# Weighed values of an attention kernel divided by VectorE through 32x32 squares instead of turns on TensorE

## What was changed

The weighed values of each block of eight heads are taken from `ps_o` by a VectorE transpose in squares of 32x32 (`turn_weighed`), into `ps_d[0]` or, where that bank is in use by the network of stage 1 or by the last unit, into `sums`. In such a square the sum of the probabilities is a column beside the 16 values, so VectorE takes the reciprocal, multiplies into `ps_d[1]`, and transposes in squares again (`divide`). The order of the features that results is taken up on the host, in the rows of the output weights and the bias of the values (`turned`). The turns of the sums and the context on TensorE and the copies of the sums on ScalarE are gone for all units but the last. `take_ctx` and `project_out` come in one slot for all stages. ScalarE's sign change of a joint (`turn_joint` of the second block) moves from slot 9 to 8. In the fill the query copies of the second block go before the joints, and the warming matmuls go from 34 to 70 in one step with 14 more in the next.

```diff
-    "pe_turn_sums": (3, 3), "dve_normalise": (3, 3), "pe_turn_ctx": (6, 5, 5), "act_take_ctx": (6, 5, 5),
-    "pe_project_out": ((7, 7), (6, 6), (6, 6)), "dve_residual": (8, 7), "dve_norm": 7, "pool_rstd": 9,
+    "dve_turn_weighed": (12, 1), "dve_divide": (0, 5), "act_take_ctx": 6,
+    "pe_project_out": (7, 7), "dve_residual": 8, "dve_norm": 8, "pool_rstd": 9,
...
-    "pe_weigh": (8, 0), "act_take_sums": (9, 1),
+    "pe_weigh": (8, 0), 
...
-    "act_k_first": (13, 4), "act_turn_joint": (2, 9), ...
+    "act_k_first": (13, 4), "act_turn_joint": (2, 8), ...
...
-WARM_FIRST, WARM_BETWEEN = 60, 34
+WARM_FIRST, WARM_BETWEEN, WARM_LAST = 60, 70, 14
...
+def in_sbuf(unit):
+    return unit.stage == 1 or unit.u_min == 2 * BATCH
...
-                    if a.u_min > 0:
-                        copy_joints(a, 0)
-                    copy_stacks(a, 1)
                     if a.u_min == 0:
-                        copy_joints(a, 0)
+                        copy_stacks(a, 1, "q")
+                    copy_joints(a, 0)
+                    copy_stacks(a, 1, "k" if a.u_min == 0 else "qk")
...
-            def turn_sums(d, q):
...
-                for g in range(GROUPS):
-                    last = nc.tensor.transpose(ps_d[q][:, g * P:(g + 1) * P], sums[:, g, q * P:(q + 1) * P], ident[:])
...
-            def turn_ctx(d):
...
-                        last = nc.tensor.transpose(ps_d[0][:, f * TOKENS + q * P:f * TOKENS + (q + 1) * P],
-                                                   ctx_tok[:, q, f * P:(f + 1) * P], ident[:])
...
                             keep_running(WARM_BETWEEN)
+                        else:
+                            keep_running(WARM_LAST)
...
-            def normalise(d, q):
...
+            def weighed_at(unit, j):
+                return sums[:, 0:2].rearrange("p s q -> p (s q)") if j == 0 and in_sbuf(unit) else ps_d[0][:]
+
+            def turn_weighed(c, j):
+                reached(dve, pv_mm, c, BLOCKS, j + 1)
+                if j == 0:
+                    reached(dve, normed, c, BLOCKS, BLOCKS, back=1)
+                else:
+                    reached(dve, normed, c, BLOCKS, 1)
+                    reached(dve, d_done, c, 1, 1, back=1)
+                nc.vector.transpose(weighed_at(c, j), ps_o[:]).then_inc(sums_out, 1)
+
+            def divide(d, j):
+                reached(dve, sums_out, d, BLOCKS, j + 1)
+                of = weighed_at(d, j).rearrange("p (g c f) -> p g c f", g=2, f=32)
+                by = rcp[:, j].rearrange("p (g c) -> p g c", g=2)
+                nc.vector.reciprocal(by, of[:, :, :, HEAD]).then_inc(rcp_set, 1)
+                reached(dve, d_done, d, 1, 1, back=1)
+                reached(dve, rcp_set, d, BLOCKS, j + 1)
+                divided = ps_d[1][:, j * TOKENS:(j + 1) * TOKENS]
+                nc.vector.tensor_tensor(divided.rearrange("p (c g f) -> p g c f", g=2, f=HEAD), of[:, :, :, 0:HEAD],
+                                        by[:, :, :, None].broadcast_to([P, 2, TOKENS // 32, HEAD]), ALU.mult).then_inc(normed, 1)
+                reached(dve, normed, d, BLOCKS, j + 1)
+                reached(dve, ctx_out, d, HALVES, j + 1, back=1)
+                nc.vector.transpose(sums[:, 2 + j], divided).then_inc(ctx_turned, 1)
...
-            def take_sums(c, half):
...
             def take_ctx(d):
-                reached(act, ctx_turned, d, 1, 1)
                 reached(act, o_mm, d, 1, 1, back=1)
+                reached(act, d_done, d, 1, 1, back=1)
                 for f in range(HALVES):
-                    nc.scalar.activation(ctx_feat[:, f], ps_d[0][:, f * TOKENS:(f + 1) * TOKENS], ACT.Identity,
+                    reached(act, ctx_turned, d, HALVES, f + 1)
+                    nc.scalar.activation(ctx_feat[:, f], sums[:, 2 + f], ACT.Identity,
                                          bias=col(d.stage, "v")[:, f:f + 1]).then_inc(ctx_out, 1)
```

More of the change, by code:

```diff
@@ L56 @@
     "act_max_hi": (8, 0), "dve_max_lo": (9, 1), "pe_turn_max": (10, 3), "act_take_max": (10, 3),
-    "pe_weigh": (8, 0), "act_take_sums": (9, 1),
+    "pe_weigh": (8, 0),
     "pool_bias": 1, "pool_hand_over": 14, "pool_bias_t": 14, "pe_count": 3, "dve_some": 3,
     "pe_q": (4, 4), "dve_take_q": 4, "act_part_q": 5, "pool_lo_q": 6, "pe_k": (5, 5), "act_take_k": 6, "act_part_k": (7, 6, 6), "pool_lo_k": 8,
-    "pe_fill_v": (4, 5), "act_load_ffn": 14, "pe_last_residual": 9, "pe_last_sums": 12, "dve_last_normalise": 12, "pe_last_ctx": 13, "pe_last_weigh": 12,
-    "act_k_first": (13, 4), "act_turn_joint": (2, 9), "pe_v": ((12, 14), (12, 13), (12, 14)), "act_take_v": 1, "act_x_hi": 14, "pool_x_lo": 14,
+    "pe_fill_v": (4, 5), "act_load_ffn": 14, "act_last_sums": 9, "pe_last_residual": 9, "pe_last_sums": 12, "dve_last_normalise": 12, "pe_last_ctx": 13, "pe_last_weigh": 12,
+    "act_k_first": (13, 4), "act_turn_joint": (2, 8), "pe_v": ((12, 14), (12, 13), (12, 14)), "act_take_v": 1, "act_x_hi": 14, "pool_x_lo": 14,
 }
 FFN_STEP = 6
-WARM_FIRST, WARM_BETWEEN = 60, 34
+WARM_FIRST, WARM_BETWEEN, WARM_LAST = 60, 70, 14
 SCALE = HEAD ** -0.5
@@ L134, in work @@
                 has_stage = ahead in STAGED and 0 <= u < UNITS
-                out.append((u // BATCH if has_stage else 0 <= u < UNITS, u >= 2))
+                out.append((u // BATCH if has_stage else 0 <= u < UNITS, u >= 2, ahead == -2 and u == 2 * BATCH))
         return out
@@ L308, in build @@
         m_turned, s_mm, t_mm, pv_mm = sem("m_turned"), sem("s_mm"), sem("t_mm"), sem("pv_mm")
-        sums_turned, ctx_turned, o_mm = sem("sums_turned"), sem("ctx_turned"), sem("o_mm")
+        ctx_turned, o_mm = sem("ctx_turned"), sem("o_mm")
         hid_mm, ffn_mm = sem("hid_mm"), sem("ffn_mm")
@@ L380, in load_mask, with copy_stacks @@
                                  ).then_inc(mask_ready[e.p], 16)
-            def copy_stacks(a, j):
+            def copy_stacks(a, j, which="qk"):
                 reached(sp, t_mm, a, HEADS, BLOCK_SLOTS * (j + 1), back=2)
@@ L387, in copy_stacks @@
                                                           (k_parts, k_second, 0, (0, 2), k_hi), (k_parts, k_second, 1, (1,), k_lo)):
+                    if (parts is q_parts) != ("q" in which) and which != "qk":
+                        continue
                     reached(sp, done, a, 1, 1)
@@ L616, in weigh_values @@
                 last.then_inc(pv_mm if groups[-1] == 1 else last_pv, 1)
-            def turn_sums(d, q):
-                if q == 0:
-                    reached(pe, sums_out, d, 2, 2)
-                    reached(pe, d_done, d, 1, 1, back=1)
-                for g in range(GROUPS):
-                    last = nc.tensor.transpose(ps_d[q][:, g * P:(g + 1) * P], sums[:, g, q * P:(q + 1) * P], ident[:])
-                last.then_inc(sums_turned, 1)
-            def turn_ctx(d):
-                reached(pe, normed, d, 2, 2)
-                for f in range(HALVES):
-                    for q in range(HALVES):
-                        last = nc.tensor.transpose(ps_d[0][:, f * TOKENS + q * P:f * TOKENS + (q + 1) * P],
-                                                   ctx_tok[:, q, f * P:(f + 1) * P], ident[:])
-                last.then_inc(ctx_turned, 1)
             def project_out(d, m):
@@ L637, in project_out @@
                     reached(pe, ctx_out, d, HALVES, HALVES)
+                    reached(pe, d_done, d, 1, 1, back=1)
                 w_out = wo[d.stage]
@@ L754, in step @@
                             project_v(a, m)
-                    if d.valid and k == AT["pe_turn_ctx"][d.stage]:
-                        turn_ctx(d)
                     if a.valid and not filling and k == AT["pe_count"]:
@@ L761, in step @@
                             turn_max(of, j, a)
-                    for q in range(HALVES):
-                        if d.valid and k == AT["pe_turn_sums"][q]:
-                            turn_sums(d, q)
                     for m in range(HALVES):
@@ L789, in step @@
                     for m in range(HALVES):
-                        if d.valid and k == AT["pe_project_out"][d.stage][m]:
+                        if d.valid and k == AT["pe_project_out"][m]:
                             project_out(d, m)
@@ L956, in normalise_last @@
                 heads = slice(BLOCK_SLOTS * f, BLOCK_SLOTS * (f + 1))
-                if f == 0:
-                    reached(dve, ctx_turned, c, 1, 1, back=1)
                 for q in range(HALVES):
@@ L964, in normalise_last @@
                     dve.wait_ge(last_rcp, HALVES * f + q + 1)
-                    nc.vector.tensor_tensor(ctx_tok[:, q].rearrange("p (s r) -> p s r", r=HEAD)[:, heads],
-                                            by_head[:, heads, 0:HEAD], rcp[:, q, heads, None].broadcast_to([P, BLOCK_SLOTS, HEAD]),
-                                            ALU.mult).then_inc(last_normed, 1)
+                    nc.vector.tensor_tensor(ctx_tok[:, q, f * P:(f + 1) * P].rearrange("p (i g r) -> p g i r", i=4, g=2),
```

(37 more changed lines are left out.)

## The program it belongs to

```python
def _mha(xq, xkv, Wq, bq, Wk, bk, Wv, bv, Wo, bo, mask, h):
    q = (xq @ Wq + bq)...            # split into heads, the same for k and v
    scores = jnp.einsum('bhqd,bhkd->bhqk', q, k) / jnp.sqrt(jnp.float32(dk))
    scores = jnp.where(mask, scores, jnp.float32(-1000000000.0))
    prob = jax.nn.softmax(scores, axis=-1)
    out = jnp.einsum('bhqk,bhkd->bhqd', prob, v)
    out = out.transpose(0, 2, 1, 3).reshape(b, lq, d)
    return out @ Wo + bo
x = tgt + _mha(tgt, tgt, sWq, ..., tgt_mask, H)
x = x + _mha(x, encoder_out, cWq, ..., src_tgt_mask, H)
x = x + (jax.nn.relu(x @ W1 + b1) @ W2 + b2)
...
out = jnp.einsum('bsd,ed->bse', concat, W_O) + residual
return (out - mu) * jax.lax.rsqrt(var + LN_EPS) * gamma + beta
```

## Where the time went without the edit

| what | value |
|---|---|
| median of 3 runs | 690.85 us (688.51 to 692.27) |
| profiled execution | 689.3 us, span 687.5 us |
| TensorE matmul busy | 653.9 us (95%) |
| VectorE busy | 391.1 us (57%) |
| ScalarE busy | 445.5 us (65%) |
| GpSimd busy | 248.1 us (36%) |
| TensorE on the chain that ended last | 78% |
| granted clock, mean | 0.978 |

### Its profile

The page is one execution under the profiler, slowest core; times in us unless marked ns, Lnnn a source line. Parts: engine busy times, 40 slices in busy tenths (PEclk is TensorE's granted clock), DMA queues, the critical chain, the costliest instruction groups (busy, mean ns, idle before and its releaser), DMA issues.

```text
span 687.5 us, 16614 instructions
## 1 busy us (share of the span) xinstructions
PE 653.9 (95%) x5278; PEld 554.2 (81%) x5326; DVE 391.1 (57%) x1052; ACT 445.5 (65%) x956; POOL 248.1 (36%) x265
## 2 busy tenths in 40 slices
PE   7799999999999999999999999999999999999884
PEld 6687788878887888898888888889888778878663
DVE  4566666766675662626262626262625877787644
ACT  4357778677788774747475756565656777777652
POOL 4426526341545352222222423231313554563101
PEclk9669999999999999999999999999999999999998
DMA  4646645455777692424242525253534576554210
GB/s 135 193 108 191 202 135 169 137 170 138 214 198 189 163 235 72 140 72 139 70 139 70 148 87 147 83 135 95 141 86 135 139 202 170 182 137 125 88 50 31
DMA packets 94517, 93.80 MB, mean 136 GB/s; under 512 B 17441, under 2 KB 84385, under 8 KB 94449
## 3 DMA queue, kind: packets, MB, share of 16 engines
q1 hardware_dynamic: 90848, 87.21, 44.7%
q10 hardware_dynamic: 2736, 3.34, 1.7%
q0 software_dynamic: 864, 2.40, 1.2%
HBM read 28.69 MB, written 6.29 MB: 51 GB/s over the span
## 4 chain that ended last, share of the span: by engine, by line
PE 78%; issue 6%; ACT 6%; DVE 4%; DMA 2%; SPq 2%; ACTq 1%; POOL 0%; DVEq 0%; POOLq 0%
PE ps_o L612 12%; PE ps_t L593 12%; PE ps_s L547 12%; PE ps_d L678 8%; PE ps_d L667 8%; PE ps_a L493 7%; PE ps_o L493 5%; PE ps_d L641 4%; ACT stack L1099 2%; PE ps_d L648 2%; PE ps_d L631 2%; PE ps_t L588 2%; ACT sums L1142 1%; PE ps_d L624 1%; SPq L391 1%
## 5 line engine op out<-in xcount | busy, mean ns | idle before, releaser
L1135 ACT ACTIVATE probs<-ps_t 128x512 f32<-128x512 f32 x384 | 225.7, 597 | 172.4 <-PE ps_t L593 170.5
L849 DVE TENSOR_REDUCE mx<-ps_s 128x2 f32<-128x512 f32 x288 | 194.9, 690 | 175.9 <-PE ps_s L547 173.3
L547 PE MATMUL ps_s<-stack 96*128 96x256 f32 x576 | 132.8, 314 | 6.7 <-DVE mx L855 2.8
L593 PE MATMUL ps_t<-stack 100*128 100x256 f32 x576 | 117.5, 287 | 0.5 <-ACT probs L1135 0.5
L855 DVE CUSTOM_DVE_ANT_0 ps_s<-ps_s,bias 128x256 f32<-128x256 f32 x192 | 78.1, 448 | 53.5 <-PE ps_s L547 52.2
L547 PEld LDWEIGHTS ps_s<-stack 96*128 96x128 f32 x576 | 93.2, 196 | 14.8 <-DVE mx L855 6.9
L612 PE MATMUL ps_o<-probs,v_c 128*32 128x256 f32 x1520 | 92.0, 382 | 0.5 <-ACT kf L1058 0.5
L593 PEld LDWEIGHTS ps_t<-stack 100*128 100x128 f32 x576 | 90.0, 192 | 2.6 <-ACT probs L1135 1.7
L1305 POOL TENSOR_TENSOR q_parts<-qf,q_parts 128x512 fp32r<-128x512 f32 x23 | 29.3, 1272 | 144.7 <-ACT q_parts L1084 144.7
L1338 POOL COPY bias_c<-bias_a 128x512 bf16<-128x512 bf16 x24 | 14.6, 609 | 166.7 <-issue 103.4
L612 PEld LDWEIGHTS ps_o<-probs,v_c 128*32 128x32 f32 x1520 | 44.8, 110 | 31.1 <-issue 0.7
(11 more groups left out here) (140 smaller groups left out, 1025.1 us busy)
## 6 DMA issues: line engine op xcount, KB each, us to landing
stack<-q_parts SPq DMA_DIRECT2D x144, 128.0 KB, 2.9
stack<-k_parts SPq DMA_DIRECT2D x144, 128.0 KB, 2.4
stack<-stack SPq DMA_DIRECT2D x96, 192.0 KB, 3.4
x_wait<-res SPq DMA_DIRECT2D x16, 256.0 KB, 2.3
xq<-x_wait SPq DMA_DIRECT2D x16, 256.0 KB, 3.2
xkv<-in_ctx SPq DMA_DIRECT2D x16, 256.0 KB, 3.9
res<-x_wait SPq DMA_DIRECT2D x16, 256.0 KB, 2.8
raw<-in_mask SPq DMA_DIRECT2D x16, 256.0 KB, 4.9
```

The source lines that it names most:

```text
L547: last = mm(ps_s[slot % 2][:, q * TOKENS:(q + 1) * TOKENS], q_stack[j][b.p][0:STACK_ROWS, slab, q * P:(q + 1) * P], k_stack[0:STACK_ROWS], ...
L593: last = mm(ps_t[slot % 2][:, k * TOKENS:(k + 1) * TOKENS], k_stack[0:MAX_ROWS, k * P:(k + 1) * P], q_stack[j][c.p][0:MAX_ROWS, slab, :], ...
L849: nc.vector.tensor_reduce(mx[b.p][:, :, place[0], place[1], place[2]], ps_s[slot % 2][:].rearrange("p (t q) -> p t q", t=HALVES), AXIS.X, ...
L1135: nc.scalar.activation(probs[:, probs_at(block_of(slot), slot % BLOCK_SLOTS)], ps_t[slot % 2][:], ACT.Exp, scale=SCALE).then_inc(exp_done, 1)
```

## Expected

TensorE was taken to set the pace, through a chain of waits between matmul groups with few gaps. The sum was 690.9 - 30.1 (turns) - 2 (ScalarE's copy) + 4 (new waits) - 4 (fill) = 658.8, so 659 us, range 647 to 672 us.

## Timing with the edit

The edit cost 0.6% of the run time.

The kernel after takes 695.46 us (median of 12 runs, 691.88 to 699.24) against 690.87 us for the kernel before, measured beside it; the ratio is 1.006, with a 95% interval of 1.0033 to 1.0087. The profiled execution took 696.1 us, with a span of 694.2 us against 687.5 us. It is slower by 0.6%, where 659 us was forecast.

What follows compares the result with a forecast made beforehand.

Steps and rivals of the forecast that it cites:

- the subtraction of 1.31 us a unit, 30.1 us in all: TensorE, all units but the last: removing eight sum turns (0.87 us) and four context turns (0.44 us) saves 30.1 us over 23 units.
- the 4 us set down for new waits: VectorE operations put between two row maxima delay the score bank TensorE wants next; charged 4 us in all.
- Prices of the transposes: VectorE: two squares transposes of 512 columns about 0.69 us each, two of 256 about 0.43 us each; 2.2 us more a unit.
- VectorE has room: Stage 0: VectorE's work rises from about 15 to 17.2 us, fitting a step of some 20.5 us.
- ScalarE's copy of the sums, 2 us: Stage 0: removing this copy, 0.47 us on the chain once a step, saves about 2 us over eight steps instead of 3.8.
- The fill, 4 us gained: First 50 us: earlier query copies and 50 more warming matmuls fill TensorE's 10 us idle time at clock 0.76; 4 us gained.
- The rival that was named: VectorE's transposes take twice their price, TensorE waits about 1.5 us a unit, ending about 695 us; slower was given 0.03.

## Review

### Why the prediction was wrong

The forecast was 659 us, and the kernel got slower, to 695.5 us. **The step that failed is the subtraction of 1.31 us a unit, 30.1 us in all, because the turns lay on the chain of waits with that length; the 4 us set down for new waits was also far too small.** The turns did lie on the chain. But the chain shows only the path that ended last, not how far behind the next one is. With nine of the twelve turns left out of the kernel before and nothing else touched, the kernel took 688.57 instead of 690.08 us (ratio 0.9945 to 0.9997), where their length is 22.6 us. TensorE's slot with the turns of the sums shrank by 0.6 us as priced, and two to three slots later it waited for VectorE's division or for the held-up scores instead. From slot 3 on VectorE was working without a pause behind a wait of about 1.1 us for ScalarE; that the turns on TensorE filled this time is read from the traces. With VectorE's count of unblocked keys moved behind the division, so that this wait no longer held the division up, the nine turns still gave only 1.6 us by the medians (684.83 against 686.43 us).

**Main cause of the measured outcome: the new work on VectorE stands in its list just ahead of things that TensorE waits for, so what TensorE saved it spent waiting.** The idle time of TensorE ahead of the output projection and of the count of blocked keys rose from 1.3 to 23.3 us. Moving the division of the second block two slots earlier, with ScalarE's bias one slot earlier and no work taken away, gave 679.02 us, 1.7% under the kernel before; VectorE was busy 433.1 us there and 432.9 us in the kernel after. So the place did it, not the amount. Moving the turn ahead of a small subtraction in slot 1 gave 689.41 us, and both moves 677.69 us: the places account for 18.1 of the 36.5 us between forecast and result.

Point by point:

- **Prices of the transposes.** Forecast 0.69 and 0.43 us from operations of the same size; measured 0.72 and 0.45 us. Right.
- **VectorE has room.** Forecast 17.2 us of work in a step of 20.5 us; in stage 0 it was busy 135.09 of 180 us, 16.5 us in a step of 22.05 us. True as a sum, and the wrong question: the turn of 0.72 us stood ahead of a row maximum that TensorE was about to need, and that made it wait, however idle VectorE is elsewhere.
- **4 us for such waits, in all.** A mis-sized term: TensorE's waits in the two places took 22.0 us. The one that was not seen at all is the output projection, which needs the division of the second block, and that came only behind the row maximum of slot 5.
- **ScalarE's copy of the sums, 2 us.** The mechanism was right and larger: slot 11 shrank by 0.6 us a step in stages 0 and 2, and the 5.2 us that TensorE had waited for ScalarE ahead of the projection of the values are gone; in stage 2 another slot took back 0.42 us a step. This part is read from the traces and was not run alone.
- **The fill, 4 us gained.** The first weighing starts 2.4 us earlier; the granted clock of the first 50 us is 0.83 instead of 0.76. The next step gave 1.6 us of that back, with a wait of 1.86 us for a transfer.
- **The rival that was named** (transposes at twice their price, 1.5 us of waiting a unit, 695 us) came near the time, in part by luck: a transpose took its forecast price and not twice that, and TensorE's new waits were 0.96 us a unit, most of them (15.0 of 23.3 us) at the output projection and not behind a held-up row maximum.

The clock took a share as well. In the kernel after it fell to 0.86 and 0.92 in the last two steps, where it stood at 1.00 before, and it fell for a while at the step into stage 2; in each, TensorE had waited several times just ahead (1.19 us for VectorE's turn at the step into stage 2). These three steps are 5.8 us longer than before. How much of that is the clock and how much the waits was not separated by a run. Between the fill and the last 15 us the trace of the kernel before has no stretch at 1.2 GHz and that of the kernel after has 17.0 us of them. Twelve projection matmuls took 2.75 us in such a stretch and 1.58 us in the next step, so by these numbers, as an estimate, the clock cost at most 7 us. That is as much as the 6.7 us by which the span grew: that the kernel is slower than before, and not merely no faster, may be the clock's doing, though its two runs with the highest mean granted clock (0.985, against 0.973 in the profiled one) still took 691.9 us. The clock does not explain the 30 us that were expected and did not come.

Open: even with both moves the kernel stays 19 us over the forecast. Its trace has 23.8 us at 1.2 GHz, so by the same estimate up to 10 us of that may be the clock. Leaving out turns with VectorE's count of unblocked keys moved out of the way gave 684.83 us and the move of the count alone 686.43 us, so one more wait taken away does not free the turns' time either; of these two only the kernel without the nine turns has stretches at 1.2 GHz, 10.2 us of them. Where the next limits lie was not followed further, and keeping the clock up in the last steps was not tried.

### What to carry to other kernels

A row on the critical chain gives the most that its removal can bring; what it does bring is the gap to the next path, and in a kernel in which several engines keep step that gap can be small: here it was a fifth of a microsecond a step. Before work is moved to a less busy engine, ask what stands right behind it in that engine's list and who waits for that, and where the first consumer of its result stands. Then place the work well ahead of its consumer: here the same instructions gave +0.6% or, two slots earlier, -1.7%.

### What the runs showed of the hardware

A VectorE subtraction of 24 columns, 0.18 us in the median of the 48 in the kernel after and 0.14 us at the least, took 0.94 us while a GpSimd subtraction of 512 columns ran, and ended 0.04 us behind it; the longest took 1.03 us there and 1.30 us in the kernel before, beside GpSimd too. A VectorE transpose of fp32 in squares of 32x32 took 0.72 us for 512 columns and 0.45 us for 256.

TensorE's granted clock, at 1.00 from the end of the fill to the last full step of the kernel before, fell to the lower level (1.2 GHz) for parts of single steps in the kernels with fewer matmuls, 6.8 us in all where nine of the twelve turns were left out of the kernel before and 17.0 us in the kernel after. A matmul group showed it: twelve projection matmuls took 2.75 us right after a wait of 1.19 us, against 1.58 us in the next step.
